# Attention row sums: key tile 6 moves from TensorE's direct list into GpSimd's running sum

## The chip, the cores and the metric

One core of a Trainium2 chip runs the whole kernel. The metric is the time of one execution on the device in microseconds (us); smaller is better. The engines are named as in the profile: PE is TensorE (PEld its weight loads), DVE is VectorE, ACT is ScalarE, POOL is GpSimd, SP issues the DMAs.

## The reference

A transformer layer in fp32 on x of shape (4, 1024, 512), with 16 heads of 32:

```
x = x + layernorm(attention(layernorm(x)))     # q, k, v, output projection, all with bias
x = x + layernorm(ffn(layernorm(x)))           # dense + top-2-of-8 LoRA experts of rank 16
attention: probs = softmax(q k^T / sqrt(32)); out = probs v
```

The change touches only the softmax's denominators: for every query and head, the sum of exp(score) over 1024 keys.

## The kernel before

There are three stages: q/k/v projections, attention, and the output projection with the feed-forward part. Attention goes over 16 units (`UNITS`): a unit is one batch element and 4 heads (`HG`). A unit has 16 steps (`ESTEPS`): two halves of 512 queries, each with 8 key tiles `kt` of 128 keys (`KT`), so step s is half s // 8 and key tile s % 8. Unit 0 stands outside a loop, units 1 to 12 are four passes of a loop over three units, units 13, 14 and 15 stand behind it. Every engine has its own program, in order; semaphores tie them together.

In one step, TensorE computes the scores of the next step, one matmul per head (L966, `a_s`); ScalarE takes the exponential of each into one of six slots of `a_probs` (L884, `SLOTS`, a tile of 128 x 4 heads x 512 queries); TensorE multiplies the step's tile with v (L976, `a_o`). Between these TensorE computes score maxima for later units (L592, `m_pm`), which VectorE reduces (L607). A weighted-sum or row-sum matmul in fp32 shows as two passes, so four heads make eight PE instructions.

The denominators are made from the same exponentials. GpSimd adds the tiles of the list `BY_POOL` into a running sum `acc_p[:, h]`, one buffer for each half: its first add joins the first two tiles of the list (key tiles 0 and 1), each later one adds a tile and waits for the add before it (L860, `padd_done`). TensorE multiplies by ones: first each tile of `BY_PE` directly (L991), then the running sum (L995), all into one bank. It does so for half 0 at the end of step 10 (`SUM0`), for half 1 at the end of step 2 of the next unit (`SUM1`), where it stands in TensorE's program order:

```
for n, tile in enumerate(alone):            # L989, alone: the tiles of BY_PE
    for head in range(HG):
        nc.tensor.matmul(pd[...], ones[:, :], tile[:, head], start=n == 0, stop=False)   # L991
pe.wait_ge(padd_done, added(u, h, BY_POOL[-1]))                                          # L993
for head in range(HG):
    last = nc.tensor.matmul(pd[...], ones[:, :], acc_p[:, h, head], start=False, stop=True)  # L995
```

ScalarE copies the sums out (L895, `a_den`). A slot of `a_probs` is reused six steps later; before that ScalarE waits (`slot_free`, L869) for the weighted sum of the old tile and for its use in the denominators: the sum's matmuls if the tile is in `BY_PE`, GpSimd's add if it is in `BY_POOL`.

The last unit (15) has lists of its own: GpSimd adds key tiles 0, 2, 4, 6 (`BY_POOL_LAST`, three adds in each half), VectorE adds 1, 3, 5, 7 head by head into `acc_d` (L928), and VectorE also splits the weights of the next stage there (L701, L703). Its scores use the banks of the maxima, `m_pm`.

Of the kernel before, what the change touches and what calls it, by code (L numbers as in the profile page):

```python
# [475 lines left out]
LOAD_AFTER = 2  # L476


BY_PE, BY_DVE_LAST = (6, 7), (1, 3, 5, 7)
BY_POOL, BY_POOL_LAST = (tuple(kt for kt in range(KT) if kt not in d) for d in (BY_PE, BY_DVE_LAST))  # L480
LAST = UNITS - 1
SUM0, SUM1 = 10, 2
# [1097 lines left out]
```

## Time and profile before

| | us |
|---|---|
| median of 3 runs (1507.12 to 1508.1) | 1507.36 |
| the profiled execution | 1507.88 |
| its span, first to last instruction | 1506.1 |
| TensorE busy | 1448.3 (96%) |
| GpSimd busy | 930.4 (62%) |
| VectorE busy | 999.7 (66%) |
| ScalarE busy | 804.5 (53%) |

Times in rows count from the start of the span. Attention lies between about 320 and 1215 us. In a time-ordered row, xN says that N instructions of a kind that follow each other are merged, and the bracket at its end gives the idle time ahead of the first and what ended it. The ends of matmuls are modelled and overlap, so starts are what to compare.

### The profile page before, as it was taken

Reading aid. Unit: us, or ns where it says so; the run is one execution under the profiler, and the core shown is the slowest. Engines: PE = TensorE matmul, PEld = TensorE weight load, DVE = VectorE, ACT = ScalarE, POOL = GpSimd, SP = SyncE. Lnnn points to the kernel's source line nnn. Section 1 sums busy time; section 2 is a strip of 40 time slices with the busy share of each in tenths; the row PEclk is TensorE's granted clock in tenths of the full one; section 3 lists DMA queues with packets and bytes.
Section 4 is the critical chain, followed back from the end, with each engine's and each line's share of the span. In section 5 each row is a group of like instructions: output and inputs, shape, how many; then the busy total and the mean of one; then the engine's idle time right before and its main releaser. Section 6 shows DMA issues by size and latency. Waiting matters only on the chain. (4 is left out here: it accounts for less than half of the span.)

```text
span 1506.1 us, 24393 instructions
## 1 busy us (share of the span) xinstructions
PE 1448.3 (96%) x7552; PEld 885.8 (59%) x7552; DVE 999.7 (66%) x1617; ACT 804.5 (53%) x1448; POOL 930.4 (62%) x386
## 2 busy tenths in 40 slices
PE   6999999989999999999999999999999769999996
PEld 5887888854444444444444444444443248888885
DVE  5534433867776767767767767677674957887874
ACT  5323222125666666666767666666667624444442
POOL 0000000027878788788788787887887627888883
PEclk9999999989999999999999999999999979999998
DMA  7476444750413413422431440440402223444430
GB/s 274 174 201 240 174 174 147 203 155 23 108 37 87 113 47 71 113 60 57 113 77 40 114 93 31 107 106 18 107 9 85 75 57 100 137 123 131 130 107 36
DMA packets 116330, 160.07 MB, mean 106 GB/s; under 512 B 15236, under 2 KB 66052, under 8 KB 116228
## 3 DMA queue, kind: packets, MB, share of 16 engines
q1 hardware_dynamic: 116232, 158.79, 37.9%
q8 instruction: 58, 0.95, 0.3%
q14 instruction: 40, 0.33, 0.1%
HBM read 98.92 MB, written 59.24 MB: 105 GB/s over the span
## 5 line engine op out<-in xcount | busy, mean ns | idle before, releaser
L607 DVE TENSOR_REDUCE m_nmax<-m_pm 128x1 f32<-128x1024 f32 x512 | 605.7, 1219 | 242.5 <-PE m_pm L592 240.4
L884 ACT ACTIVATE a_probs<-a_s 128x512 f32<-128x512 f32 x960 | 530.1, 598 | 221.5 <-PE a_s L966 200.5
L862 POOL TENSOR_TENSOR a_acc_p<-a_acc_p,a_probs 128x2048 f32<-128x2048 f32 x124 | 570.3, 4599 | 13.9 <-ACT a_probs L884 2.6
L966 PE MATMUL a_s<-m_q,m_k 98*128 98x512 f32 x960 | 375.9, 428 | 6.3 <-DVE a_ones L955 4.3
L966 PEld LDWEIGHTS a_s<-m_q,m_k 98*128 98x128 f32 x960 | 181.0, 189 | 265.0 <-ACT a_probs L884 202.8
L592 PE MATMUL m_pm<-m_k,m_q 96*128 96x512 f32 x1024 | 325.0, 400 | 2.7 <-DVE m_nmax L607 2.7
L862 POOL TENSOR_TENSOR a_acc_p<-a_probs 128x2048 f32<-128x2048 f32 x32 | 147.7, 4615 | 231.0 <-ACT a_probs L884 231.0
L976 PE MATMUL a_o<-a_probs,a_vs 128*32 128x512 f32 x2048 | 274.5, 608 | 12.3 <-ACT a_probs L884 12.3
L592 PEld LDWEIGHTS m_pm<-m_k,m_q 96*128 96x128 f32 x1024 | 192.0, 190 | 42.3 <-DVE m_nmax L607 5.7
L241 POOL TENSOR_TENSOR q_rstd<-q_veps,q_mhalf 128x4 f32<-128x4 f32 x8 | 8.1, 1013 | 228.8 <-DVE q_veps L316 228.8
L77 PE MATMUL q_pp<-q_xT_hi,q_w_hi 128*128 128x512 f32 x256 | 104.0, 406 | 1.4 <-DVE q_xT_lo L324 1.4
L976 PEld LDWEIGHTS a_o<-a_probs,a_vs 128*32 128x32 f32 x2048 | 40.4, 108 | 106.2 <-ACT a_probs L884 82.1
L77 PE MATMUL q_pp<-q_xT_lo,q_w_hi 128*128 128x512 f32 x256 | 101.9, 398 | 0.0
L77 PE MATMUL q_pp<-q_xT_hi,q_w_lo 128*128 128x512 f32 x256 | 101.9, 398 | 0.0
L260 ACT ACTIVATE q_o_hi<-q_pp,q_bias 128x512 fp32r<-128x512 f32 x64 | 42.3, 683 | 107.8 <-PE q_pp L77 96.4
L330 DVE SCALAR_TENSOR_TENSOR q_o_lo<-q_pp,q_bias,q_o_hi 128x512 fp32r<-128x512 f32 x64 | 46.7, 749 | 79.9 <-ACT q_o_hi L260 79.5
L1296 ACT CAST s_xT_hi<-m_pm 128x512 fp32r<-128x512 f32 x32 | 18.8, 588 | 86.4 <-PE m_pm L1496 86.4
L991 PE MATMUL a_s<-a_probs,a_ones 128*32 128x512 f32 x480 | 57.7, 598 | 0.0
L77 PE MATMUL f_pf<-s_w_hi,s_xT_hi 128*128 128x512 f32 x128 | 56.3, 440 | 0.0
L336 DVE TENSOR_TENSOR q_o_v<-q_pp,q_bv 128x512 f32<-128x512 f32 x32 | 22.1, 691 | 51.4 <-PE q_pp L77 51.4
L77 PEld LDWEIGHTS q_pp<-q_xT_hi,q_w_hi 128*128 128x128 f32 x256 | 48.7, 190 | 12.6 <-DVE q_xT_lo L324 1.8
L895 ACT COPY a_den<-a_s 128x512 f32<-128x512 f32 x32 | 18.8, 587 | 69.6 <-PE a_s L995 69.6
(123 smaller groups left out, 1924.4 us busy)
## 6 DMA issues: line engine op xcount, KB each, us to landing
qk_hi<-q_o_hi SPq DMA_DIRECT2D x64, 256.0 KB, 2.3
qk_lo<-q_o_lo SPq DMA_DIRECT2D x64, 256.0 KB, 2.5
m_q<-qk_hi SPq DMA_DIRECT2D x32, 512.0 KB, 6.6
m_k<-qk_hi SPq DMA_DIRECT2D x32, 512.0 KB, 13.6
v_d<-q_o_v SPq DMA_DIRECT2D x32, 256.0 KB, 2.3
m_q<-qk_lo SPq DMA_DIRECT2D x16, 512.0 KB, 8.8
m_k<-qk_lo SPq DMA_DIRECT2D x16, 512.0 KB, 13.0
a_vs<-v_d SPq DMA_DIRECT2D x16, 512.0 KB, 15.0
```

The costliest lines, as they stand in the source:

```text
L77: last = nc.tensor.matmul(out, w, x, start=start and k == 0 and j == 0, stop=stop and k == n - 1 and j == 2)
L260: nc.scalar.activation(o_hi[:, s], pp[:, s], ACT.Identity, bias=bias[:, m // G, m % G:m % G + 1], scale=1.0).then_inc(hi_done, 1)
L330: nc.vector.scalar_tensor_tensor(o_lo[:, s], pp[:, s], bias[:, m // G, m % G:m % G + 1], f32(o_hi[:, s]), ALU.add, ALU.subtract).then_inc( ...
L336: nc.vector.tensor_add(o_v[:, t], pp[:, t], bv_rep[:, :]).then_inc(v_done, 1)
L592: last = self.nc.tensor.matmul(self.pm[:, buf, keys], self.q[r][0:3 * DH, h, qt * P:(qt + 1) * P], self.k[r][0:3 * DH, h, keys], start=Tru ...
L607: self.nc.vector.tensor_reduce(self.nmax[:, r, m:m + 1], self.pm[:, m % 2], AX.X, ALU.max, negate=True).then_inc(self.taken[m % 2], 1)
L862: nc.gpsimd.tensor_tensor(acc_p[:, h], before, probs[:, (ESTEPS * r + s) % SLOTS], ALU.add).then_inc(padd_done, 1)
L884: nc.scalar.activation(probs[:, (ESTEPS * r + s) % SLOTS, h], score_bank(u, s, h), ACT.Exp, scale=SCALE).then_inc(s_taken, 1)
L895: nc.scalar.copy(den[:, h], sum_bank(u, h)).then_inc(s_taken, 1)
L966: nc.tensor.matmul(score_bank(u, s, h), mx.k[r][0:STACK, h, kt * P:(kt + 1) * P], mx.q[r][0:STACK, h, half * QH:(half + 1) * QH], start=Tr ...
L976: last = nc.tensor.matmul(po[rows_h, :], vs[:, r, kt, rows_h], probs[:, (ESTEPS * r + s) % SLOTS, h], start=kt == 0, stop=kt == KT - 1)
L991: nc.tensor.matmul(pd[head * DH:(head + 1) * DH, :], ones[:, :], tile[:, head], start=n == 0, stop=False)
```

## The change

Key tile 6 leaves `BY_PE` and so enters `BY_POOL`. In units 0 to 14 GpSimd makes six adds per half (its list is 0 to 6) in place of five, and waits for the exponentials of key tile 6 ahead of the sixth. TensorE's direct list is key tile 7 alone: one tile of L991 in place of two. The reuse of key tile 6's slot waits for GpSimd's add in place of the sum's matmuls, and L993 waits for the sixth add. The lists of the last unit are as before.

```diff
-BY_PE, BY_DVE_LAST = (6, 7), (1, 3, 5, 7)
+BY_PE, BY_DVE_LAST = (7,), (1, 3, 5, 7)
 BY_POOL, BY_POOL_LAST = (tuple(kt for kt in range(KT) if kt not in d) for d in (BY_PE, BY_DVE_LAST))
```

## Rows read from the trace of the kernel before

**Rows 1.** Page, busy time of each engine, share of the span, instructions.

```profile
PE 1448.3 (96%) x7552; PEld 885.8 (59%) x7552; DVE 999.7 (66%) x1617; ACT 804.5 (53%) x1448; POOL 930.4 (62%) x386
```

**Rows 2.** Stretches: one unit in the loop; length, busy time and instructions by engine.

```profile
445.98:501.05 55.07, 55.07 (x306) 26.58 (x305) 38.65 (x36) 37.27 (x69) 45.84 (x11) 1.00 0.34 79
```

**Rows 3.** Order of time, GpSimd: start, length, what, idle before and its end.

```profile
366.21 18.76 POOL L862 TENSOR_TENSOR a_acc_p<-a_acc_p,a_probs 128x2048 f32<-128x2048 f32 x4
390.77 4.57 POOL L862 TENSOR_TENSOR a_acc_p<-a_probs 128x2048 f32<-128x2048 f32 x1 [5.80 <-ACT a_probs L884]
...
721.51 4.57 POOL L862 TENSOR_TENSOR a_acc_p<-a_probs 128x2048 f32<-128x2048 f32 x1 [4.47 <-ACT a_probs L884]
726.16 18.58 POOL L862 TENSOR_TENSOR a_acc_p<-a_acc_p,a_probs 128x2048 f32<-128x2048 f32 x4
...
1135.93 4.58 POOL L862 TENSOR_TENSOR a_acc_p<-a_probs 128x2048 f32<-128x2048 f32 x1 [3.88 <-ACT a_probs L884]
1140.66 18.73 POOL L862 TENSOR_TENSOR a_acc_p<-a_acc_p,a_probs 128x2048 f32<-128x2048 f32 x4
```

**Rows 4.** Order of time, TensorE, the sum of unit 1's first half.

```profile
423.54 1.92 PE L991 MATMUL a_s<-a_probs,a_ones 128*32 128x512 f32 x16
425.29 1.04 PE L995 MATMUL a_s<-a_acc_p,a_ones 128*32 128x512 f32 x8
```

**Rows 5.** Order of time, GpSimd, in the stage after attention.

```profile
1281.37 0.55 POOL L1232 TENSOR_TENSOR f_ln_f_rstd<-f_ln_f_veps,f_mhalf 128x1 f32<-128x1 f32 x1 [0.44 <-DVE f_ln_f_veps L1339]
1281.89 1.28 POOL L1241 TENSOR_TENSOR f_on<-s_ot,s_rec 128x512 f32<-128x512 f32 x1
...
1286.36 1.28 POOL L1258 TENSOR_TENSOR f_z<-f_z,f_x 128x512 f32<-128x512 f32 x1
1287.81 1.30 POOL L1254 TENSOR_TENSOR f_x<-s_xt,f_y 128x512 f32<-128x512 f32 x1 [0.17 <-POOL f_z L1258]
```

**Rows 6.** Order of time, ScalarE: copies of the sums, units 3 to 5.

```profile
564.25 0.59 ACT L895 COPY a_den<-a_s 128x512 f32<-128x512 f32 x1 [2.15 <-PE a_s L995]
591.75 0.59 ACT L895 COPY a_den<-a_s 128x512 f32<-128x512 f32 x1 [2.15 <-PE a_s L995]
619.47 0.59 ACT L895 COPY a_den<-a_s 128x512 f32<-128x512 f32 x1 [2.14 <-PE a_s L995]
...
646.85 0.59 ACT L895 COPY a_den<-a_s 128x512 f32<-128x512 f32 x1 [2.15 <-PE a_s L995]
```

**Rows 7.** One tile, the running sum: durations in ns (min/median/max), first and last start.

```profile
L995 PEld LDWEIGHTS a_s<-a_acc_p,a_ones x256: 110/110/178, 369.7 to 1211.8; 128*32 128x32 f32 x128
...
L862 POOL TENSOR_TENSOR a_acc_p<-a_acc_p,a_probs x124: 4505/4583/6264, 335.5 to 1196.0; 128x2048 f32<-128x2048 f32 x124
```

**Rows 8.** Order of time in the last unit, each engine read by itself.

```profile
1166.04 1.04 PE L995 MATMUL a_s<-a_acc_p,a_ones 128*32 128x512 f32 x8
...
1169.78 4.59 POOL L862 TENSOR_TENSOR a_acc_p<-a_acc_p,a_probs 128x2048 f32<-128x2048 f32 x1 [2.27 <-ACT a_probs L884]
...
1174.51 4.83 POOL L862 TENSOR_TENSOR a_acc_p<-a_acc_p,a_probs 128x2048 f32<-128x2048 f32 x1
...
1183.61 5.67 POOL L862 TENSOR_TENSOR a_acc_p<-a_probs 128x2048 f32<-128x2048 f32 x1 [4.27 <-ACT a_probs L884]
1189.60 10.91 POOL L862 TENSOR_TENSOR a_acc_p<-a_acc_p,a_probs 128x2048 f32<-128x2048 f32 x2 [0.32 <-ACT a_probs L884]
...
1165.02 3.05 DVE L928 TENSOR_TENSOR a_acc_d<-a_probs 128x512 f32<-128x512 f32 x1 [14.80 <-ACT a_probs L884]
...
1165.02 4.85 DVE L928 TENSOR_TENSOR a_acc_d<-a_probs 128x512 f32<-128x512 f32 x4 [14.80 <-ACT a_probs L884]
...
1174.84 5.05 DVE L928 TENSOR_TENSOR a_acc_d<-a_acc_d,a_probs 128x512 f32<-128x512 f32 x1
...
1167.64 9.60 ACT L884 ACTIVATE a_probs<-m_pm 128x512 f32<-128x512 f32 x18
...
1204.85 2.06 ACT L884 ACTIVATE a_probs<-m_pm 128x512 f32<-128x512 f32 x4 [11.09 <-DVE a_acc_d L928]
```

## Prediction

> **What bounds the kernel now.** I read the page's busy shares first: TensorE is busy for 96% of the span, GpSimd for 62% [rows 1]. The change touches only attention (about 320 to 1215 us), so the second view was the busy time of one steady unit of that stage. In 55.07 us TensorE is busy all 55.07, the other engines 37 to 46 us, GpSimd 45.84 with 11 instructions begun [rows 2]. TensorE sets the pace, and GpSimd is second. Third, the time order of GpSimd: each half of a unit is one chain of five adds, and ahead of every chain GpSimd sits idle for 3.9 to 5.8 us until the exponentials of the second key tile arrive [rows 3]. That idle time is all that a sixth add can be put into. The add is longer than it. So the question is no longer what TensorE saves, but whether GpSimd becomes the pacemaker.
>
> **What TensorE saves.** In one half the direct tiles' matmuls (L991) start at 423.54, those on the running sum (L995) at 425.29: 1.75 us for two tiles, 0.87 us for one [rows 4]. One tile goes from each of 30 halves (units 0 to 14; the last unit keeps its own lists): 26.2 us, if TensorE stayed the bound. Twelve halves take 721.51 - 390.77 = 330.74 us, 27.56 each [rows 3]; TensorE alone would then need 26.69.
>
> **What GpSimd gains.** Five adds last from 721.51 to 726.16 + 18.58 = 744.74, or 23.23 us. One add records 4.58, so the spacing inside the chain is (23.23 - 4.58) / 4 = 4.66: every add waits for the semaphore of the one before it. Six make 23.23 + 4.66 = 27.89 us [rows 3]. The first add of a half has no such wait. No row shows it following an add at once; the nearest are the later stage's small GpSimd operations. One with no dependence starts 0.03 us ahead of its predecessor's recorded end (1281.37 + 0.55 against 1281.89), a dependent one 0.17 after it (1286.36 + 1.28 against 1287.81) [rows 5]. The first add is the independent sort, so I take -0.03, and +0.08, the gap inside the chain, as the upper end. A half then costs GpSimd 27.86 us: more than TensorE's 26.69, and more than the 27.56 of today. In the units outside the loop (0, 13, 14) five adds take 1140.66 + 18.73 - 1135.93 = 23.46 us, so the spacing is 4.72 and a half 28.15 [rows 3].
>
> Had I added recorded durations, six adds would be 6 x 4.58 = 27.48 us, which would still fit into 27.56. The Trainium skill, "Perfetto Trace Analysis", section "GPSIMD Engine Instruction", says to time GpSimd by the spacing of starts and not by the reported span. By the spans the change would come out about 3 us faster; by the spacing it comes out slower. The 23.23 us of five adds decide it here for the spacing.
>
> **How it is queued.** GpSimd starts saturated in unit 1. The chain of unit 0's second half ends at 366.21 + 18.76 + 4.72 = 389.69; the next first add, at 390.77 today, comes at 389.90, since one sum ahead of it is 0.87 shorter [rows 3]. From there GpSimd never waits: exponentials come every 26.7 us or as GpSimd allows. At first TensorE runs ahead. It would reach the running sum of unit 1's first half at 425.29 - 3 x 0.87 = 422.7, GpSimd ends it at 389.90 + 27.89 = 417.8: 4.9 us of slack, of which each half takes 27.86 - 26.69 = 1.17. After four to five halves, in unit 3, TensorE stops at L995 for GpSimd, and then in every half. Behind that wait stand all its later scores, maxima and weighted sums, in order, and so ScalarE and VectorE. The slots of the exponentials bind later than that: the slot of key tile 6 is free when its add ends, and its next user comes after the sum. GpSimd's next first add needs the exponentials of step 1 or 9, which precede the sum at step 2 or 10, so the stall does not starve GpSimd again.
>
> **The sum to the last running sum.** 24 halves in the loop: 24 x 27.86 = 668.6. Four in units 13 and 14: 4 x 28.15 = 112.6. The loop's return: the halves' sums are copied 27.50 us apart across it, 27.38 elsewhere [rows 6], so 0.12 for TensorE; I take the same for GpSimd, three times, 0.4 (below nothing is excluded; above, all that the idle of 4.47 us today could hide). End: 389.90 + 668.6 + 112.6 + 0.4 = 1171.5. The first matmul on that sum starts some 0.1 after it (weight load 0.11 [rows 7]): 1171.6 against 1166.04 today [rows 8], **+5.6 us**. TensorE without GpSimd would be there at 1166.04 - 26.2 = 1139.8, so the last sum is GpSimd's by far, and TensorE should be seen to wait about 32 us in all.
>
> **The last unit.** Its VectorE adds and GpSimd adds get in each other's way. A VectorE add of (4.85 - 3.05) / 3 = 0.6 us took 3.05 when issued during a GpSimd add, and 5.05 when caught behind the next: one VectorE add gets through per GpSimd add [rows 8]. Today GpSimd is idle before and between its first two adds there, and VectorE's first four adds end at 1169.87, 3.8 us after the sum's first matmul. Now GpSimd is busy up to the sum and goes on with its three adds without a pause, since exponentials 2, 4 and 6 are there. The four VectorE adds end about 3 x 4.97 + 0.6 = 15.5 us after the release (4.97: from 1174.37 to 1179.34, one GpSimd add with one of VectorE ahead of it). Exponential 7 needs the slot of key tile 1, which they free: it began 1167.64 + 12 x 0.533 = 1174.04, 8.0 after the sum; now 15.5, or 7.4 late. Then part is given back. VectorE's split of the next stage's weights, today for the most part blocked behind GpSimd's second chain, then falls into the gap ahead of that chain. But the four adds behind the split meet the chain, which starts at 1183.61 - 1166.04 + 7.4 = 25.0 after the sum. Its second add begins 1189.60 - 1183.61 = 6.0 later, when an exponential comes, at 31.0. One VectorE add gets through ahead of it, one ahead of the third: 31.0 + 2 x 4.97 = 40.9. The last two take 1.2 more, and the exponential that waits for the four begins at 42.2, against 1204.85 - 1166.04 = 38.8 today [rows 8]. I take **+3.4**, with 0 (all of it absorbed in today's wait of 11.09 us) and 7.4 (nothing given back) as ends.
>
> After that the order is today's, moved as a whole. In total 5.6 + 3.4 = +9.0 on the profiled 1507.88, or 1516.9. That execution is 0.5 above the median of the runs, so the forecast for the median is 1507.36 + 9.0 = **1516.4 us**. Ends: GpSimd's part 4 (no cost of the loop, 4.66 also outside it) to 9 (every gap 0.08), the last unit 0 to 7.4: 1511 to 1523.
>
> **Rivals.** *TensorE stays the bound* (the other side): 1507.36 - 26.2 = 1481.2. For it stands the 96% of TensorE; against it that six adds must fit into 26.69 us, 4.45 each, and the shortest of 124 is 4.505 [rows 7]. It decides only below that spacing. 4%. The Trainium skill, "Perfetto Trace Analysis", section "Identifying the Most-Contended Engine", speaks against the change too: it judges TensorE by its weight loads and GpSimd by occupancy, here 26.58 / 55.07 = 48% against 45.84 / 55.07 = 83% [rows 2], so GpSimd is the engine to relieve. By TensorE's busy share the sum is -26.2, by that rule GpSimd's chains set it, as in the forecast.
>
> *The adds follow each other without a gap*: 28 x 27.48 puts the last sum at 1159.3, -6.7, with the last unit's +3.4 about 1504. Against it, each of 32 chains shows the gaps. 4%.
>
> *The last unit gives time back*: if VectorE's split, freed from GpSimd, ends early enough for its adds to slip in ahead of GpSimd's second chain, the wait of 11.09 us shrinks by some 4: 5.6 - 4 = +1.6, 1509. It decides on about 1 us of alignment. 10%.
>
> *GpSimd pays at the loop's ends*, where today's 3.9 to 5.8 us of idle hide everything: up to four times 4.47, +18 more, 1525 to 1535. Nothing shows such a cost, nothing excludes it. 10%.
>
> **How the numbers follow.** The forecast keeps 72%. The range 1511 to 1523 leaves out most of the rivals and a little of its own spread, two in ten. A measurement here tells about 0.2%, or 3 us, from no change. Faster: both rivals of that sign less the part within 3 us, 6%. Within: most of "gives time back", 9%. Slower: 85%.
>
> **What will show it.** Right: GpSimd's idle ahead of its first adds is gone from unit 2 on, its chains start 27.8 to 27.9 us apart, and L995 waits for GpSimd about 1.2 us in each half from unit 3, 30 us in all; L991 shows 240 fewer matmuls; in the last unit exponential 7 waits for VectorE. Wrong: GpSimd still idle for exponentials in late units (TensorE is the bound), a spacing off 4.66, long gaps at the loop's return, or a last unit no longer than today's.

## The result, and the profile after

| | before | after |
|---|---|---|
| median, us (range, runs) | 1507.07 (1506.26 to 1508.1, 6) | 1518.97 (1513.82 to 1520.78, 6) |
| the profiled execution | 1507.88 | 1519.08 |
| its span | 1506.1 | 1517.3 |

The kernel became slower: after to before is 1.0074, with a 95% interval of 1.0059 to 1.0089. The forecast was 1516.4 in a range of 1511 to 1523.

The page of the changed kernel, engine by engine (busy time, share of the span, instructions), answers [rows 1]:

```profile
PE 1433.2 (94%) x7312; PEld 875.5 (58%) x7312; DVE 1002.7 (66%) x1617; ACT 805.5 (53%) x1448; POOL 1065.3 (70%) x416
```

TensorE has 240 instructions fewer, GpSimd 30 more. TensorE has less to do and the kernel takes longer, so TensorE no longer sets the pace everywhere. Two units in the view of stretches show it, one early in the loop and one later (length, then busy time and count for PE, PEld, DVE, ACT and POOL, granted clock, DMA share, GB/s); they answer [rows 2]:

```profile
446.40:502.17 55.77, 55.77 (x304) 27.10 (x303) 40.82 (x37) 38.87 (x71) 54.98 (x13) 1.00 0.37 87
725.21:780.91 55.70, 53.91 (x289) 25.84 (x289) 38.64 (x35) 37.28 (x68) 54.92 (x14) 1.00 0.33 78
```

A unit takes 55.7 us in place of 55.07. GpSimd fills all of it but 0.8 us, which is the gaps between its adds. TensorE is still busy throughout in the early unit, and idle for 1.79 us in the later one. GpSimd's order of time (start, length, operation; in brackets the idle time ahead and what ended it) answers [rows 3]:

```profile
331.48 4.59 POOL L862 TENSOR_TENSOR a_acc_p<-a_probs 128x2048 f32<-128x2048 f32 x1 [93.15 <-ACT a_probs L884]
...
390.64 4.57 POOL L862 TENSOR_TENSOR a_acc_p<-a_probs 128x2048 f32<-128x2048 f32 x1 [0.19 <-ACT a_probs L884]
395.29 23.25 POOL L862 TENSOR_TENSOR a_acc_p<-a_acc_p,a_probs 128x2048 f32<-128x2048 f32 x5
418.48 4.60 POOL L862 TENSOR_TENSOR a_acc_p<-a_probs 128x2048 f32<-128x2048 f32 x1
...
1059.69 4.58 POOL L862 TENSOR_TENSOR a_acc_p<-a_probs 128x2048 f32<-128x2048 f32 x1
1087.85 4.57 POOL L862 TENSOR_TENSOR a_acc_p<-a_probs 128x2048 f32<-128x2048 f32 x1
...
1144.20 4.58 POOL L862 TENSOR_TENSOR a_acc_p<-a_probs 128x2048 f32<-128x2048 f32 x1
...
1160.76 13.88 POOL L862 TENSOR_TENSOR a_acc_p<-a_acc_p,a_probs 128x2048 f32<-128x2048 f32 x3 [2.54 <-ACT a_probs L884]
1174.59 4.99 POOL L862 TENSOR_TENSOR a_acc_p<-a_probs 128x2048 f32<-128x2048 f32 x1
...
1202.27 4.59 POOL L862 TENSOR_TENSOR a_acc_p<-a_probs 128x2048 f32<-128x2048 f32 x1 [12.75 <-ACT a_probs L884]
1208.41 9.59 POOL L862 TENSOR_TENSOR a_acc_p<-a_acc_p,a_probs 128x2048 f32<-128x2048 f32 x2 [1.55 <-ACT a_probs L884]
```

The idle time of 3.9 to 5.8 us ahead of each chain is gone. In the loop the chains start (1059.69 - 418.48) / 23 = 27.88 us apart. Behind it they are 1087.85 - 1059.69 = 28.16 apart. Near the end, in the second half of unit 14, stands an idle time of 2.54 us in the middle of a chain, ahead of its fourth add. The view names ScalarE's exponentials as its end, but those of that key tile had been done by 1150.25, ten microseconds earlier, so the reason is another; the experiments come back to it.

TensorE's side, first its waits for GpSimd (sum in us, times, longest), then the order of time, which answers [rows 4] and the first row of [rows 8]:

```profile
PEld a_s L995 <- POOL a_acc_p L862: 44.7, 24, 3.3
...
PE a_s L995 <- POOL a_acc_p L862: 22.3, 22, 1.6
```

```profile
422.55 1.06 PE L991 MATMUL a_s<-a_probs,a_ones 128*32 128x512 f32 x8
423.44 1.04 PE L995 MATMUL a_s<-a_acc_p,a_ones 128*32 128x512 f32 x8
...
558.07 1.06 PE L995 MATMUL a_s<-a_acc_p,a_ones 128*32 128x512 f32 x8 [0.81 <-POOL a_acc_p L862]
...
1144.30 1.06 PE L995 MATMUL a_s<-a_acc_p,a_ones 128*32 128x512 f32 x8 [1.45 <-POOL a_acc_p L862]
...
1174.69 1.94 PE L995 MATMUL a_s<-a_acc_p,a_ones 128*32 128x512 f32 x8 [1.55 <-POOL a_acc_p L862]
...
1190.80 2.26 PE L966 MATMUL m_pm<-m_q,m_k 98*128 98x512 f32 x4 [4.25 <-ACT a_probs L884]
...
1223.10 1.94 PE L991 MATMUL a_s<-a_acc_d,a_ones 128*32 128x512 f32 x8 [6.21 <-DVE a_acc_d L928]
1230.84 0.80 PE L77 MATMUL f_py<-wo_hi,s_o_hi 128*128 128x512 f32 x1 [4.10 <-DVE s_o_lo L1468]
...
1235.56 0.39 PE L77 MATMUL f_py<-wo_lo,s_o_hi 128*128 128x512 f32 x1
```

One direct tile costs 423.44 - 422.55 = 0.89 us. TensorE stops for GpSimd first in unit 3, at 558.07, then in most halves. The last running sum of six adds, that of unit 14's second half, starts at 1174.69, 8.65 us later than the 1166.04 of [rows 8]. From there the last unit takes 1230.84 - 1174.69 = 56.15 us to the first matmul of the next stage. In the kernel before, the running sum of unit 14's first half, the first matmul of the next stage and the fourteenth, the first short one, are these:

```profile
1143.01 1.04 PE L995 MATMUL a_s<-a_acc_p,a_ones 128*32 128x512 f32 x8
...
1217.57 0.79 PE L77 MATMUL f_py<-wo_hi,s_o_hi 128*128 128x512 f32 x1 [4.12 <-DVE s_o_lo L1468]
...
1223.28 0.40 PE L77 MATMUL f_py<-wo_lo,s_o_hi 128*128 128x512 f32 x1
```

The 8.65 us come almost all in one half. At the sum of unit 14's first half the two kernels are only 1144.30 - 1143.01 = 1.29 us apart: GpSimd's chains are 0.3 us longer than TensorE's old halves, but at first GpSimd has time in hand, which they use up: its first chain in the loop ends at 418.54, and the old sum came at 425.29 [rows 4]. The last half took 1166.04 - 1143.01 = 23.03 us before, since TensorE has no maxima left to compute (its last L592 there starts at 1146.7). GpSimd's six adds take no less there than elsewhere, and with the late add they make 1174.69 - 1144.30 = 30.39 us.

The last unit took 1217.57 - 1166.04 = 51.53 us before, so it is 4.62 longer. The next stage got shorter: 1517.3 - 1230.84 = 286.46 us against 1506.1 - 1217.57 = 288.53, or 2.07 less. About half of that is at its start, where the first matmuls run at a granted clock of 0.50, the lower level of 1.2 GHz: the fourteenth starts 1235.56 - 1230.84 = 4.72 us behind the first, before 1223.28 - 1217.57 = 5.71. About as much is at its end, where the mean granted clock is 0.86 in the last 14.4 us, before 0.72 in the last 15.4. In e7 and e10, below, which have the change too, the same stage takes 288.6 and 288.4 us, so these 2 us do not belong to the change as such. With 8.65 + 4.62 - 2.07 = 11.2 the whole difference of the two spans is placed.

In the last unit, VectorE and ScalarE, each in order of time, answer [rows 8]:

```profile
1172.16 3.02 DVE L928 TENSOR_TENSOR a_acc_d<-a_probs 128x512 f32<-128x512 f32 x1 [20.60 <-ACT a_probs L884]
1175.10 5.02 DVE L928 TENSOR_TENSOR a_acc_d<-a_probs 128x512 f32<-128x512 f32 x1
1180.05 5.08 DVE L928 TENSOR_TENSOR a_acc_d<-a_probs 128x512 f32<-128x512 f32 x1
1185.05 5.02 DVE L928 TENSOR_TENSOR a_acc_d<-a_probs 128x512 f32<-128x512 f32 x1
...
1205.85 7.77 DVE L928 TENSOR_TENSOR a_acc_d<-a_probs 128x512 f32<-128x512 f32 x4 [4.67 <-PE a_s L995]
1213.72 9.23 DVE L928 TENSOR_TENSOR a_acc_d<-a_acc_d,a_probs 128x512 f32<-128x512 f32 x8
...
1190.15 3.05 ACT L884 ACTIVATE a_probs<-m_pm 128x512 f32<-128x512 f32 x6 [5.23 <-DVE a_acc_d L928]
...
1213.70 2.06 ACT L884 ACTIVATE a_probs<-m_pm 128x512 f32<-128x512 f32 x4 [1.12 <-DVE a_acc_d L928]
```

The first of VectorE's four adds comes during a GpSimd add, and each of the next three is as long as a whole one. Exponential 7 starts 1190.15 - 1174.69 = 15.5 us after the sum, and exponential 15 starts 39.0 after it.

### The profile page after: what moved, and what is told of

Same layout as the page of the kernel before. It is cut to its first block and busy times, and to the rows that moved or that the text cites. A ratio compares the mean times of both kernels' runs of the same rounds, so it can differ in the third digit from the quotient of the medians.

```text
span 1517.3 us, 23997 instructions
## 1 busy us (share of the span) xinstructions
PE 1433.2 (94%) x7312; PEld 875.5 (58%) x7312; DVE 1002.7 (66%) x1617; ACT 805.5 (53%) x1448; POOL 1065.3 (70%) x416
## 5 line engine op out<-in xcount | busy, mean ns | idle before, releaser
L862 POOL TENSOR_TENSOR a_acc_p<-a_acc_p,a_probs 128x2048 f32<-128x2048 f32 x154 | 706.8, 4590 | 18.4 <-ACT a_probs L884 4.5
L592 PE MATMUL m_pm<-m_k,m_q 96*128 96x512 f32 x1024 | 325.3, 400 | 2.7 <-DVE m_nmax L607 2.7
L592 PEld LDWEIGHTS m_pm<-m_k,m_q 96*128 96x128 f32 x1024 | 192.1, 190 | 42.3 <-DVE m_nmax L607 5.8
L995 PE MATMUL a_s<-a_acc_p,a_ones 128*32 128x512 f32 x256 | 35.7, 630 | 22.3 <-POOL a_acc_p L862 22.3
```

Of the source, the lines that this page charges most:

```text
L592: last = self.nc.tensor.matmul(self.pm[:, buf, keys], self.q[r][0:3 * DH, h, qt * P:(qt + 1) * P], self.k[r][0:3 * DH, h, keys], start=Tru ...
L862: nc.gpsimd.tensor_tensor(acc_p[:, h], before, probs[:, (ESTEPS * r + s) % SLOTS], ALU.add).then_inc(padd_done, 1)
L995: last = nc.tensor.matmul(pd[head * DH:(head + 1) * DH, :], ones[:, :], acc_p[:, h, head], start=False, stop=True)
```

## The experiments

All times are set against runs of the kernel before on the same chip. The theory: GpSimd's chain of six adds is longer than what TensorE needs in a half, so TensorE's saving buys nothing and GpSimd's length sets the time. The rivals are TensorE's own saving and costs at the loop's ends.

**e1, TensorE's part alone.** Key tile 6 goes to nobody: the sums lack it, and the reuse of its slot waits for the weighted sum alone.

```diff
-BY_POOL, BY_POOL_LAST = (tuple(kt for kt in range(KT) if kt not in d) for d in (BY_PE, BY_DVE_LAST))
+BY_POOL, BY_POOL_LAST = (0, 1, 2, 3, 4, 5), (0, 2, 4, 6)
...
-                    else:
+                    elif is_last(old_u) or old_kt in BY_POOL:
```

> TensorE's part alone: it takes key tile 7 only, GpSimd keeps its five adds, and key tile 6 is left out of the sums. If GpSimd's sixth add is what costs, TensorE is the bound again and gives the whole saving: 30 x 0.87 = 26 us under the kernel before, about 1481, with GpSimd idle some 3.5 us ahead of each half and no wait of L995. If the time of attention hangs on something else (the exponentials' loop, the place of the sum), the saving is small: 1500 or more.

Measured: 1478.25 us, 0.9807 of before (0.979 to 0.9823). TensorE's saving is real, 29 us, 3 more than expected; why is not traced. GpSimd with five adds (its order of time in one stretch) now waits ahead of each chain, and the chains start (603.22 - 549.71) / 2 = 26.8 us apart, the pace of TensorE alone:

```profile
549.71 4.57 POOL L862 TENSOR_TENSOR a_acc_p<-a_probs 128x2048 f32<-128x2048 f32 x1 [3.62 <-ACT a_probs L884]
...
603.22 4.59 POOL L862 TENSOR_TENSOR a_acc_p<-a_probs 128x2048 f32<-128x2048 f32 x1 [3.65 <-ACT a_probs L884]
```

In TensorE's order of time the last running sum comes early too:

```profile
1139.03 1.04 PE L995 MATMUL a_s<-a_acc_p,a_ones 128*32 128x512 f32 x8
```

**e2, GpSimd's part alone.** The kernel before, with a sixth add on GpSimd; TensorE keeps both tiles, so key tile 6 is counted twice.

```diff
-BY_POOL, BY_POOL_LAST = (tuple(kt for kt in range(KT) if kt not in d) for d in (BY_PE, BY_DVE_LAST))
+BY_POOL, BY_POOL_LAST = (0, 1, 2, 3, 4, 5, 6), (0, 2, 4, 6)
```

> GpSimd's part alone: six adds in each half, while TensorE still takes key tiles 6 and 7 directly (key tile 6 counts twice in the sums). If GpSimd's chain sets the pace, TensorE's extra 0.87 us per half falls into its wait: as the changed kernel within 3 us, 1516 to 1522, with halves 27.9 us apart and a shorter wait at L995. If TensorE still sets part of the pace, the 26 us come on top: about 1545.

Measured: 1518.08 us, 1.0071 (1.0054 to 1.0088), the time of the changed kernel with none of its saving. Its wait and its GpSimd in order of time:

```profile
PEld a_s L995 <- POOL a_acc_p L862: 8.0, 10, 1.6
```

```profile
418.99 4.58 POOL L862 TENSOR_TENSOR a_acc_p<-a_probs 128x2048 f32<-128x2048 f32 x1
...
446.85 4.61 POOL L862 TENSOR_TENSOR a_acc_p<-a_probs 128x2048 f32<-128x2048 f32 x1
```

The chains are 27.86 us apart as in the changed kernel. Only the wait differs: TensorE's two tiles fill what is waiting time there. With e1 this settles the main question. Six adds set the time, and the 0.9 us of matmuls are worth nothing behind them.

**e3, six adds in the first half only.** If the chain must fit, one half at six and one at five makes 27.86 + 23.2 = 51.1 us of GpSimd in a unit, with room to spare. The lines not shown look the lists up by half.

```diff
-BY_PE, BY_DVE_LAST = (7,), (1, 3, 5, 7)
+BY_DVE_LAST, BY_POOL_LAST = (1, 3, 5, 7), (0, 2, 4, 6)
+BY_PE = ((7,), (6, 7))
+BY_POOL = tuple(tuple(kt for kt in range(KT) if kt not in d) for d in BY_PE)
...
```

> The move in the first half of each unit only: six GpSimd adds and one direct tile there, five adds and two tiles in the second half. GpSimd then needs 27.9 + 23.2 = 51.1 us in a unit, TensorE 55.1 - 0.87 = 54.3. If GpSimd's chains cost only where their sum over a unit is above TensorE's, TensorE is the bound and the time falls by 15 x 0.87 = 13 us to about 1494, with the last unit as in the kernel before. If one long chain already stalls its own sum, it is 1500 or more.

Measured: 1507.11 us, 0.9997 (0.9987 to 1.0007). The forecast missed by 13 us. Its GpSimd, in order of time, shows where:

```profile
497.41 4.58 POOL L864 TENSOR_TENSOR a_acc_p<-a_probs 128x2048 f32<-128x2048 f32 x1 [3.12 <-ACT a_probs L886]
...
557.19 4.58 POOL L864 TENSOR_TENSOR a_acc_p<-a_probs 128x2048 f32<-128x2048 f32 x1 [8.67 <-ACT a_probs L886]
...
611.68 4.59 POOL L864 TENSOR_TENSOR a_acc_p<-a_probs 128x2048 f32<-128x2048 f32 x1 [3.38 <-ACT a_probs L886]
```

A unit inside a pass of the loop takes 611.68 - 557.19 = 54.5 us, as hoped; one across the loop's return takes 59.8 (497.41 to 557.19). Its waits, and TensorE in order of time at that return:

```profile
PE a_s L968 <- issue: 7.1, 3, 2.7
```

```profile
550.44 0.79 PE L968 MATMUL a_s<-m_q,m_k 98*128 98x512 f32 x1 [2.65 <-issue]
```

TensorE stood for 2.65 us with nothing that the profile shows to wait for; the other two such waits, 2.34 us at 718.63 and 2.15 at 886.94, are at the other two returns. The view of stretches shows the granted clock (third last column) afterwards:

```profile
551.00:557.00 6.00, 6.00 (x19) 3.04 (x18) 2.23 (x2) 2.38 (x5) 0.00 (x0) 0.53 0.00 0
557.00:563.00 6.00, 6.00 (x35) 2.61 (x37) 4.32 (x5) 4.17 (x9) 5.73 (x2) 1.00 0.55 125
```

For 6 us behind this idle time the clock is near its lower level of 1.2 GHz, and TensorE gets through 19 instructions where it does 35 at 2.4 GHz. The 16 that are missing are worth 16 / 35 x 6 = 2.7 us, by this estimate as much as the idle time itself. This is the dearest of the three returns: in the 6 us behind the others the mean granted clock is 0.65 and 0.72.

**e6, six adds in the second half only**, to see whether the half matters. The edit is against e3.

```diff
-BY_PE = ((7,), (6, 7))
+BY_PE = ((6, 7), (7,))
```

> The move in the second half of each unit only (six adds there, five in the first), with the loop. GpSimd's and TensorE's sums over a unit are those of the move in the first half: 1494 if nothing is lost at the loop's return. If the loss there goes with the half that has the long chain, it differs from 1507 in whole; if any change of TensorE's code inside the loop brings it, it is 1505 to 1508 again.

Measured: 1507.69 us, 1.0005 (0.9996 to 1.0015). The same loss, and again L968 stands idle three times with nothing to wait for, 7.8 us in all and 2.8 at most.

**e5, e3 without TensorE's loop.** TensorE's program is written out, all 16 units in a row; the other engines keep their loops.

```diff
-            units(pe, unit)
+            for u in range(UNITS):
+                unit(u, u % RING, u // RING)
```

> The move in the first half of each unit only, with TensorE's program over the units written out in place of its loop of three units. In the run with the loop, units inside a pass took 54.2 to 54.5 us as forecast, and the first unit of each pass 56.3 to 59.8, with TensorE idle for nothing the profile shows. If that idle belongs to the return of TensorE's loop, it goes, and the time is 1494 to 1496. If it belongs to the lists of key tiles or to another engine, the long units stay and the time is 1505 or more.

Measured: 1495.72 us, 0.9924 (0.9907 to 0.994). The idle times at the returns are gone, and 11.4 us come back.

**e9, the control: the kernel before with TensorE written out**, by the edit of e5.

> The kernel before with TensorE's program written out, and nothing else: the control for the move in the first half with the program written out. If the 12 us gained there come from the move, this is 1507 within 2 us. If writing out alone gains, it is 1496 to 1500.

Measured: 1508.12 us, 1.0003 (0.9994 to 1.0013). Writing out is worth nothing by itself, so the gain of e5 belongs to the shorter half of TensorE, once the loop's return does not eat it.

**e11, six adds in 20 of 30 halves**, on top of e5: both halves of every third unit, the first half of the others. The lines not shown look the lists up by unit and half.

```diff
-BY_PE = ((7,), (6, 7))
+BY_PE = (((7,), (7,)), ((7,), (6, 7)), ((7,), (6, 7)))
...
```

> With TensorE's program written out: six adds in the first half of every unit, and in the second half of each third unit too (units 0, 3, 6, 9, 12): 20 halves of 30 moved in place of 15. Over three units GpSimd needs 4 x 27.86 + 2 x 23.2 = 157.8 us, TensorE 3 x 55.1 - 4 x 0.87 = 161.8, so TensorE stays the bound and 5 x 0.87 = 4.4 us more come off 1495.7: 1491. If a run of three long chains already stalls a sum, the time is 1494 or more.

Measured: 1490.70 us, 0.9888 (0.9872 to 0.9905), 17.4 below the 1508.08 of before on that chip. That is 20 halves at 0.87 us, and faster than both kernels. In a stretch of about three units TensorE and GpSimd are nearly level:

```profile
445.00:610.00 165.00, 165.00 (x900) 80.11 (x899) 118.30 (x107) 114.00 (x209) 158.77 (x36) 1.00 0.35 82
```

**e4, VectorE's first add ahead of GpSimd's in the last unit.** If GpSimd let VectorE's first group pass, exponential 7 would not wait.

```diff
+                            if is_last(u) and h == 0:
+                                pool.wait_ge(dadd_done, 1)
```

> The changed kernel, and in the last unit GpSimd's first chain waits until VectorE's first four adds are done. If the last unit is dearer because VectorE's adds get through one by one between GpSimd's, exponential 7 starts some 7 us earlier and the time falls by about 3.5 us against the changed kernel, to 1513 to 1516. If the last unit's extra time is from elsewhere, the time stays at 1519 or rises by the 2.4 us of the wait.

Measured: 1519.22 us, 1.0076 (1.0059 to 1.0093), no gain where 3.5 us were hoped for. Its VectorE and ScalarE in order of time:

```profile
1171.23 4.82 DVE L930 TENSOR_TENSOR a_acc_d<-a_probs 128x512 f32<-128x512 f32 x4 [20.60 <-ACT a_probs L886]
...
1181.89 17.25 DVE L930 TENSOR_TENSOR a_acc_d<-a_acc_d,a_probs 128x512 f32<-128x512 f32 x8 [5.85 <-ACT a_probs L886]
...
1216.19 2.07 ACT L886 ACTIVATE a_probs<-m_pm 128x512 f32<-128x512 f32 x4 [6.45 <-DVE a_acc_d L930]
```

The first four adds pass at once, in 4.82 us, and the next eight pay for it, 17.25 us. Exponential 15 begins later than in the changed kernel: the running sum starts at 1173.75 here, 42.4 us earlier, against 39.0. Letting VectorE go first moved the contest and did not end it.

**e7, the next stage's weight loads four steps later**, in case they caused the idle time of 2.54 us in GpSimd's chain.

```diff
-                sp.wait_ge(pv_done, ESTEPS * u)
+                sp.wait_ge(pv_done, ESTEPS * u + 4)
```

> The changed kernel, with the next stage's loads (weights, x, attention output) held back on SP's queue from step 0 to step 4 of the last unit. GpSimd's fourth add of unit 14's second half starts 2.5 us late in each profile of six adds so far, some 8 us after its exponentials are done and just as these loads begin. If the loads delay it, the gap closes and the time falls by about 2.5 us to 1516. If not, the gap stays and the time is 1519 or, where the later loads are themselves waited for, more.

Measured: 1518.78 us, 1.0077 (1.006 to 1.0094). The first weight load was issued at 1179.69, long after the gap, and the gap stands. GpSimd in order of time:

```profile
1160.11 13.87 POOL L862 TENSOR_TENSOR a_acc_p<-a_acc_p,a_probs 128x2048 f32<-128x2048 f32 x3 [2.52 <-ACT a_probs L884]
```

This run also shows how far the last unit varies. It takes 1228.26 - 1174.03 = 54.23 us here, 2.7 above before where the changed kernel's profile has 4.62. VectorE's order of time has its last eight adds at the length of before:

```profile
1215.63 5.10 DVE L928 TENSOR_TENSOR a_acc_d<-a_acc_d,a_probs 128x512 f32<-128x512 f32 x8
```

Exponential 7 comes 11.1 us after the sum and exponential 15 41.6, in place of 15.5 and 39.0.

**e8, unit 14 with the old lists**, the other units as changed: it gives GpSimd two adds of air ahead of the last unit. The lines not shown use these lists and the changed count of adds.

```diff
+SHORT = LAST - 1
+def by_pe(u):
+    return (6, 7) if isinstance(u, int) and u == SHORT else BY_PE
...
```

> The changed kernel, with unit 14 as before (five adds, two direct tiles). GpSimd then has 8 us less to do ahead of the last unit and catches up with TensorE there. If what the change costs is GpSimd's lag when the last unit begins, in the sum itself and in the VectorE adds caught behind it, the last sum of unit 14 comes within 1 us of the kernel before, the last unit takes what it took before, and the time is 1508 to 1510. If the cost is spread over the 30 halves, one unit gives back a fifteenth of it: 1518.

Measured: 1511.53 us, 1.0029 (1.0016 to 1.0041). One unit of fifteen gives back 7.4 of 11.9 us, so the cost is not spread over the halves; 1508 to 1510 had been expected. The last unit takes 1223.63 - 1171.14 = 52.49 us, close to the 51.53 of before, so most of its extra time goes with GpSimd's lag at its start. But the last running sum, at 1171.14, is 5.1 later than before. The gap is there as well, ahead of the fifth add of the half and 5.45 us long (GpSimd, order of time), and ScalarE then waits 4.86 us for the slot that this add frees, and TensorE for ScalarE:

```profile
1143.07 13.99 POOL L873 TENSOR_TENSOR a_acc_p<-a_acc_p,a_probs 128x2048 f32<-128x2048 f32 x3
...
1162.51 4.50 POOL L873 TENSOR_TENSOR a_acc_p<-a_acc_p,a_probs 128x2048 f32<-128x2048 f32 x1 [5.45 <-PE m_pm L977]
```

Counted in GpSimd's code (unit 0, the loop's three units once, units 13 and 14), it is the 70th add in both: 12 + 36 + 12 + 6 + 4 there, 12 + 36 + 12 + 5 + 5 here.

**e10, the changed kernel with GpSimd written out**, by the edit of e5 on `units(pool, unit)`.

> The changed kernel with GpSimd's program over the units written out in place of its loop. In the profiles of six adds per half, the late add of unit 14 is the 70th add in the order of GpSimd's code, wherever it falls in time, and adds outside the loop follow each other after 4.72 us, inside it after 4.66. If both are the cost of code that GpSimd runs for the first time, the 70th add (unit 5, second half, fourth add) is late by about 2.5 us, others after it too, all halves take 28.15 us, and since GpSimd sets the pace the time rises by 24 x 0.29 = 7 us and 2.5 per further late add: 1525 to 1535. If the late add belongs to the end of the stage, it stays in unit 14 and the time is 1519.

Measured: 1523.79 us, 1.0105 (1.0088 to 1.0122), just below the range expected. The 70th add, in unit 5, is not late. GpSimd in order of time:

```profile
587.14 4.58 POOL L862 TENSOR_TENSOR a_acc_p<-a_probs 128x2048 f32<-128x2048 f32 x1
...
615.35 4.57 POOL L862 TENSOR_TENSOR a_acc_p<-a_probs 128x2048 f32<-128x2048 f32 x1
...
1156.12 23.36 POOL L862 TENSOR_TENSOR a_acc_p<-a_acc_p,a_probs 128x2048 f32<-128x2048 f32 x5
```

Its chains are 28.2 us apart everywhere, as outside the loop before. That would be 24 x 0.29 = 7 us more; but the gap in unit 14 is gone (five adds in 23.36 us), so some 2.2 come off, and 4.8 were measured (3.8, when each kernel is set against its own runs of the kernel before). In these runs the gap stands only where GpSimd's program has its loop; why straight code has the wider spacing stays open.

## Why the prediction was right, and where its steps missed

| step | forecast, us | measured, us |
|---|---|---|
| attention begins (first add 331.48 against 330.74) | 0 | +0.74 |
| GpSimd's chains up to the last running sum | +5.6 | +5.7 |
| late add in unit 14 | 0 | +2.2 |
| last unit | +3.4 | +4.62 |
| next stage | 0 | -2.07 |
| sum | +9.0 | +11.2 |

The late add is the length of its chain, 1174.59 - 1144.20 = 30.39 us, less 28.18, the mean of the two ahead of it. That the total comes so near is in part luck: 0.74, 2.2 and 1.2 us that no step had are set off by 2.07 that no step had either.

**GpSimd becomes the pacemaker: right.** e1 and e2 take the two halves of the change apart and show it. The spacing of 27.86 us came out at 27.88, that of 28.15 at 28.16. The first chain of unit 1 began at 390.64; the forecast was 389.90, and attention as a whole began 0.74 later. The point that was not in the rows, the first add behind a running one, starts 0.06 us ahead of the recorded end (395.29 + 23.25 = 418.54 against 418.48); the forecast took 0.03.

**TensorE's wait: place right; the wait's row is short of the forecast, the loss fits it.** It begins in unit 3. The matmul row has 22.3 us against the forecast of 32, and 1.79 us of idle time in a unit is 0.9 a half against 1.2. The ends of matmuls are modelled, so this row need not hold the whole wait. e1 measures it better, where GpSimd does not hold TensorE up: its last running sum starts at 1139.03, with 1139.8 forecast for TensorE alone, and the changed kernel's starts 35.7 us later. Less 1.25 for the later begin of attention (first add 331.48 against 330.23) and 2.2 for the late add, 32 are left.

**Loop's ends: the rival fell, with a remainder.** At the loop's returns GpSimd's spacing shows no cost. The three copies of the sums at 559.20, 587.04 and 614.88 are as evenly spaced as those of [rows 6]. But behind the loop the late add costs 2.2 us on the path, which the forecast had put at nothing. It also makes the slots bind, which the forecast had put later than the sum: ScalarE waits 3.38 us for the slot that this add frees, and TensorE 2.31 for ScalarE (at 1165.38 and 1166.03, ahead of the sum).

**Last unit: first step right, second wrong, sum 1.2 low.** Exponential 7 came 15.5 us after the sum, as forecast (7.5 later than before; the forecast's 7.4 is a slip of 0.1). The Trainium skill, "SBUF — State Buffer", section "Who interferes with whom", says that a VectorE operation with two inputs in SBUF and a GpSimd operation that reads SBUF hold a shared port in turn, and that the one issued second waits for the whole of the other. The trace agrees: 0.6 us of work recorded as 5.02, 5.08 and 5.02 beside adds of 4.6.

Exponential 15 was forecast 42.2 us after the sum and came at 39.0, only 0.2 later than before (38.8), so the +3.4 that the forecast hung on it did not come about there. First, GpSimd's second chain came 1202.27 - 1174.69 = 27.6 us after the sum, not 25.0. TensorE had stood idle for 4.25 us ahead of 1190.80, waiting for exponential 7, and from 1190 to 1199 its granted clock is 0.50, the lower level; before and in e7 this part of the unit runs at 1.00. From exponential 7 to the unit's first sum TensorE takes 1204.67 - 1190.15 = 14.5 us, before 1185.86 - 1174.04 = 11.8. The forecast had no such term. Second, VectorE's second group did not start behind the split: it waited 4.67 us for that sum (L995), because `acc_d` is used again, a wait that the forecast had not counted. Its four adds then took 7.77 us, not two whole GpSimd adds more. What was forecast as unchanged is what grew: the eight adds after them met GpSimd's second chain (1208.41 to 1218.00) and took 9.23 us in place of 5.10. They end 1213.72 + 9.23 - 1174.69 = 48.3 us after the sum, against 43.9 before, and TensorE waits 6.21 us for them.

That 4.62 lies near 3.4 is luck, as the cost arose elsewhere. This order of events is that of one profiled execution: in e4 and e7 exponential 15 came 42.4 and 41.6 us after the sum, near the forecast, and the last eight adds took 5.10. With six adds in unit 14 the last unit came out 2.7 (e7) to 4.62 us longer, and which adds meet the chain changes from kernel to kernel.

**Last unit gives time back: fell.** The last unit became longer. The 2.07 us that did come back came in the next stage, beside a higher granted clock at its two ends, which no case held.

## What to carry to other kernels

Before work moves from the bounding engine to a helper, compare the helper's chain, measured start to start with all its gaps, with the pace that the bounding engine will have after the move. 27.86 against 26.7 us says that GpSimd becomes the pacemaker, and 27.86 against the 27.56 of before that nothing is gained; the recorded durations alone (27.48) would have told a small gain. When one whole step is too much, move it in some of the repetitions: 20 halves of 30 gained 17.4 us (with TensorE's loop written out) where 30 lost 11.9. Look at the end of the stage by itself: a difference of 0.3 us a half hardly showed until the last half, where the bounding engine had little left to do (23.03 us) and the helper as much as ever, so a little air for the helper just there bought back most of the loss (e8).

## What the hardware showed unexpectedly

A loop's return can cost TensorE 2.2 to 2.8 us of idle time, and a lower clock behind it (a mean of 0.50 to 0.72 in the next 6 us). It did in e3 and e6, three times each; the kernel before, the changed one, e1 and e2, with the same loop, show no such row. Why only in those is open.

GpSimd's late add (2.5 us, 5.45 in e8) keeps its place in the code and not in time. In e10, without a loop, small gaps of 0.50, 0.44 and 0.43 us stand at 450.87, 752.01 and 1052.84, ahead of adds 26, 90 and 154: 64 adds apart each time. The Trainium skill, "Runtime: NRT & Kernel Launch", section "Instruction fetch mechanics", says that an engine's code is refilled in blocks of 256 instructions, mostly hidden, and that a taken branch whose target is not in the window held stalls the engine. The even distance in code and the idle times around loops agree with that. The length does not: in e10's trace 64 adds and their waits are about 128 instructions, half of such a block. No run here took the code's place as its only variable, so the cause is not shown.
